# A selective-scan kernel: softplus intermediates in PSUM, diagonals in portions, side work at other steps

### What is the reference?

```python
x_dbl = jnp.einsum('bkdl,kcd->bkcl', xs, xproj_w)
dts, Bs, Cs = (x_dbl[:, :, :R], x_dbl[:, :, R:R + N], x_dbl[:, :, R + N:])
delta = jax.nn.softplus(jnp.einsum('bkrl,kdr->bkdl', dts, dt_w) + dt_b[None, :, :, None])
A = -jnp.exp(A_logs)
...
def step(h, inp):
    u_t, d_t, B_t, C_t = inp
    h = jnp.exp(d_t[..., None] * A) * h + (d_t * u_t)[..., None] * B_t[:, :, None, :]
    return (h, jnp.einsum('bkdn,bkn->bkd', h, C_t))
```

### What was edited?

s = 1 + e and Ln(s) are written to the PSUM pair ST, in which TensorE had put v, instead of to duT and du. ST is then held until the sum is done (sum_done) and not only until relu. VectorE's two corrections, which were one stage, are two (3 and 5), Ln is stage 4, GpSimd's work stage 6 and the turn to duT stage 7; in a chain that begins at step b they stand at b + 1 (1, 2, 3), b + 2 (5, 6) and b + 3 (4: ScalarE runs ahead). ScalarE's waits on the last readers of duT and du go away or move to the turn. A state's diagonal is made in two portions of four pieces at two successive steps, over ten steps from the second step of the last tile. GpSimd multiplies by C first and then makes du B for the step three ahead (before: du B for two ahead, then C).

```diff
--- before.py
+++ after.py
@@ -179,7 +179,6 @@
         z_loaded = count("z_loaded", 0, 16, 0)
         st_full = count("st_full", 0, U0, U1)
         dts_done = count("dts_done", 0, K, K)
-        relu_done = count("relu_done", 0, K * 3, K * CT)
         bt_done = count("bt_done", 0, K, K)
         diag_made = count("diag_made", 0, K * NH * ND, K * NH * ND)
         turn_done = count("turn_done", 0, 3, CT)
@@ -238,18 +237,18 @@
                     plan.setdefault(p, []).append((*what, stages))
             return plan
 
-        def chain(b, *later):
-            return (b, 0), (b + 1, 1), (b + 2, 2, 3, 4), (b + 3, 5), (b + 9, 6)
-
-        LAST = ((("delta", 2), chain(30)),
-                (("next rows",), ((41, 0), (42, 1), (43, 2), (44, 3), (45, 4))), (("next bt",), ((46, 0), (47, 1))))
-        PLAN_3 = planned((("delta", 0), chain(8)), (("delta", 1), chain(19)), *LAST)
-        FIRST_3 = planned((("delta", 1), ((24, 0, 1), (25, 2, 3, 4), (26, 5), (31, 6))), *LAST)
-        TURN_3 = planned((("turn", 0), ((13, 0), (14, 1))), (("turn", 1), ((23, 0), (24, 1))),
-                         (("turn", 2), ((34, 0), (35, 1))))
+        def chain(b, turned):
+            return (b, 0), (b + 1, 1, 2, 3), (b + 2, 5, 6), (b + 3, 4), (turned, 7)
+
+        NEXT = ((("next rows",), ((42, 0), (43, 1), (44, 2), (45, 3), (46, 4))), (("next bt",), ((47, 0, 1),)))
+        PLAN_3 = planned((("delta", 0), chain(8, 17)), (("delta", 1), chain(19, 28)), (("delta", 2), chain(30, 39)), *NEXT)
+        FIRST_3 = planned((("delta", 1), ((24, 0, 1, 2, 3, 5), (25, 4, 6), (31, 7))),
+                          (("delta", 2), chain(32, 40)), *NEXT)
+        TURN_3 = planned((("turn", 0), ((14, 0), (15, 1))), (("turn", 1), ((25, 0), (26, 1))),
+                         (("turn", 2), ((36, 0), (37, 1))))
         PLAN_2 = planned((("rows",), ((1, 0), (2, 1), (3, 3), (4, 4))), (("bt",), ((5, 0), (6, 1))),
-                         (("delta", 0), ((8, 0, 1), (9, 2, 3, 4), (10, 5), (15, 6))),
-                         (("delta", 1), ((16, 0, 1), (17, 2, 3, 4), (18, 5), (23, 6))))
+                         (("delta", 0), ((8, 0, 1, 2, 3), (9, 4, 5, 6), (15, 7))),
+                         (("delta", 1), ((16, 0, 1, 2, 3), (17, 4, 5, 6), (23, 7))))
         TURN_2 = planned((("turn", 0), ((13, 0, 1),)), (("turn", 1), ((21, 0, 1),)))
 
         def side_work(T, s):
@@ -277,7 +276,7 @@
                 rows(0, stage)
             for stage in range(2):
                 bt(0, stage)
-            for stage in range(7):
+            for stage in range(8):
                 delta_of(0, 0, stage)
 
         def scans(T, step, ahead=0, after=lambda s: None, **do):
@@ -311,8 +310,8 @@
 
             units = dict(rows=lambda k, stage: stage or unit(("rows", k), dts_done, k + 1),
                          bt=lambda k, stage: stage or unit(("bt", k), bt_done, k + 1),
-                         delta=lambda k, tile, stage: unit(("delta", k, tile), relu_done, k * T + tile + 1)
-                         if stage == 0 else unit(("duT", k, tile), duT_done, k * T + tile + 1) if stage == 6 else None,
+                         delta=lambda k, tile, stage: unit(("delta", k, tile), sum_done, k * T + tile + 1)
+                         if stage == 0 else unit(("duT", k, tile), duT_done, k * T + tile + 1) if stage == 7 else None,
                          turn=lambda k, tile, stage: stage or unit(("turn", tile), turn_done, tile + 1))
             at_start(T, units["rows"], units["bt"], units["delta"])
             scans(T, lambda s: None, **units)
@@ -474,7 +473,7 @@
 
                 def delta_of(k, tile, stage):
                     i, d = k * T + tile, delta[0:P, tile, :]
-                    if stage == 5:
+                    if stage == 6:
                         e.wait_ge(rem_done.sem, I.at(rem_done, i + 1))
                         e.wait_ge(sum_done.sem, I.at(sum_done, i + 1))
                         e.tensor_tensor(out=d, in0=d, in1=sp_e[0:P, :], op=ALU.subtract)\
@@ -500,18 +499,16 @@
                                     op=ALU.mult).then_inc(mul1_done.sem, 1)
 
                 def step(s):
-                    times_b(s + 2)
-                    if KIND[s % NB] != "D":
-                        return
-                    g, k, nh, tile, n = place(T, s)
-                    if tile == 0:
-                        e.wait_ge(row_loaded[1][n].sem, row_at(I, k, nh, 1, n))
-                    h_ = h[0:P, upto("D", s) % X_SLOTS, :]
-                    e.wait_ge(scan_done.sem, I.at(scan_done, s + 1))
-                    e.tensor_tensor(out=h_, in0=h_, in1=bc[0:P, 1, n, :], op=ALU.mult).then_inc(mulc_done.sem, 1)
+                    if KIND[s % NB] == "D":
+                        g, k, nh, tile, n = place(T, s)
+                        if tile == 0:
+                            e.wait_ge(row_loaded[1][n].sem, row_at(I, k, nh, 1, n))
+                        h_ = h[0:P, upto("D", s) % X_SLOTS, :]
+                        e.wait_ge(scan_done.sem, I.at(scan_done, s + 1))
+                        e.tensor_tensor(out=h_, in0=h_, in1=bc[0:P, 1, n, :], op=ALU.mult).then_inc(mulc_done.sem, 1)
+                    times_b(s + 3)
 
                 at_start(T, idle, idle, delta_of)
-                times_b(0)
                 times_b(1)
                 scans(T, step, rows=idle, bt=idle, delta=delta_of, turn=idle)
 
@@ -614,24 +611,21 @@
                             e.wait_ge(du_done.sem, I.at(du_done, i - T + 1))
                             e.wait_ge(exp_done.sem, I.at(exp_done, last))
                         e.activation(sp_e[0:P, :], bank2(ST, P), ACT.Abs, bias=bias).then_inc(abs_done.sem, 1)
-                        e.activation(delta[0:P, tile, :], bank2(ST, P), ACT.Relu, bias=bias)\
-                            .then_inc(relu_done.sem, 1)
+                        e.activation(delta[0:P, tile, :], bank2(ST, P), ACT.Relu, bias=bias)
                     if stage == 1:
                         e.wait_ge(abs_done.sem, I.at(abs_done, i + 1))
                         e.activation(sp_e[0:P, :], sp_e[0:P, :], ACT.Exp, scale=-1.0).then_inc(e_done.sem, 1)
                     if stage == 2:
                         e.wait_ge(e_done.sem, I.at(e_done, i + 1))
+                        e.activation(bank2(ST, P), sp_e[0:P, :], ACT.Identity, bias=one[0:P, 0:1])\
+                            .then_inc(s_done.sem, 1)
+                    if stage == 4:
+                        e.wait_ge(rem_done.sem, I.at(rem_done, i + 1))
+                        e.activation(bank2(ST, P), bank2(ST, P), ACT.Ln).then_inc(ln_done.sem, 1)
+                    if stage == 7:
+                        e.wait_ge(st_full.sem, I.at(st_full, I.unit[("duT", k, tile)] + 1))
                         if k >= 1:
                             e.wait_ge(dbt_done.sem, I.at(dbt_done, upto("D", last)))
-                        e.activation(duT[0:P, tile, :], sp_e[0:P, :], ACT.Identity, bias=one[0:P, 0:1])\
-                            .then_inc(s_done.sem, 1)
-                    if stage == 3:
-                        e.wait_ge(s_done.sem, I.at(s_done, i + 1))
-                        if k >= 1:
-                            e.wait_ge(mul1_done.sem, I.at(mul1_done, upto("O", last)))
-                        e.activation(du[0:P, tile, :], duT[0:P, tile, :], ACT.Ln).then_inc(ln_done.sem, 1)
-                    if stage == 6:
-                        e.wait_ge(st_full.sem, I.at(st_full, I.unit[("duT", k, tile)] + 1))
                         e.activation(duT[:, tile, :].rearrange("p (c d) -> p c d", c=TOK)[:, :, 0:P],
                                      bank2(ST).rearrange("p (c d) -> p c d", c=TOK)[:, :, 0:P], ACT.Copy)\
                             .then_inc(duT_done.sem, 1)
@@ -644,16 +638,19 @@
                                      bank2(ST, P).rearrange("p (w c q) -> p c q w", w=WW, c=TOK), ACT.Copy)\
                             .then_inc(turn_done.sem, 1)
 
-                def diagonal(blk, n):
+                def diagonal(blk, j, part, parts):
 
                     k, nh = divmod(blk, NH)
-                    if blk:
-                        e.wait_ge(dbt_done.sem, I.at(dbt_done, upto("D", (blk * T - 1) * NB + n + 1)))
-                    e.wait_ge(bt_done.sem, I.at(bt_done, k + 1))
-                    for c in range(TOK):
+                    n = D_N[j]
+                    if part == 0:
+                        if blk:
+                            e.wait_ge(dbt_done.sem, I.at(dbt_done, upto("D", (blk * T - 1) * NB + n + 1)))
+                        e.wait_ge(bt_done.sem, I.at(bt_done, k + 1))
+                    for c in range(part, TOK, parts):
                         ins = e.activation(bc[:, 0, n, 128 * c:128 * c + 128], ident[:, :], ACT.Identity,
                                            scale=BT[:, k % 2, c, nh * NB + n:nh * NB + n + 1])
-                    ins.then_inc(diag_made.sem, 1)
+                    if part == parts - 1:
+                        ins.then_inc(diag_made.sem, 1)
 
```

(25 more changed lines are left out.)

### What did one profiled run look like?

The page is one execution under the profiler, slowest core; times in us unless marked ns, Lnnn a source line. Parts: engine busy times, 40 slices in busy tenths (PEclk is TensorE's granted clock), DMA queues, the critical chain, the costliest instruction groups (busy, mean ns, idle before and its releaser), DMA issues.

```text
span 33642.0 us, 438571 instructions
## 1 busy us (share of the span) xinstructions
PE 25268.5 (75%) x160128; PEld 20680.9 (61%) x160128; DVE 23997.4 (71%) x15664; ACT 17080.7 (51%) x25670; POOL 19990.2 (59%) x8397
## 2 busy tenths in 40 slices
PE   7777777777777777777777777777777777777777
PEld 6666566656665666666666666666656665666656
DVE  7777677767776777677767777777767776777777
ACT  5555454545544545455544555555445554545555
POOL 6655555555555555555556666655555555555666
PEclk8888888888888888888888888888888888888888
DMA  2111111111111111111111111111111111111222
GB/s 70 61 64 63 61 63 58 64 61 63 64 60 64 61 60 64 60 64 61 59 67 57 62 61 64 64 64 64 57 67 61 60 64 60 64 60 61 66 73 72
DMA packets 684090, 2111.39 MB, mean 63 GB/s; under 512 B 64545, under 2 KB 222746, under 8 KB 672454
## 3 DMA queue, kind: packets, MB, share of 16 engines
q1 hardware_dynamic: 681718, 2080.62, 18.2%
HBM read 1943.00 MB, written 140.51 MB: 62 GB/s over the span
## 4 chain that ended last, share of the span: by engine, by line
issue 37%; POOL 33%; PE 17%; DVE 7%; ACT 5%; DMA 1%; POOLq 0%; DVEq 0%; SPq 0%; ACTq 0%
POOL h L511 15%; POOL db L499 14%; POOL delta L480 3%; PE ps L966 3%; PE ps L1046 2%; PE ps L1052 2%; DVE ps L817 2%; PE ps L935 2%; DVE delta L802 2%; PE ps L895 1%; PE ps L915 1%; PE ps L1033 1%; PE ps L980 1%; DVE h L812 1%; PE ps L942 1%
## 5 line engine op out<-in xcount | busy, mean ns | idle before, releaser
L511 POOL TENSOR_TENSOR h<-h,bc 128x1024 f32<-128x1024 f32 (+1 forms) x4640 | 11154.1, 2409 | 7430.3 <-DVE h L812 7428.1
L966 PE MATMUL ps<-bc,duT 128*128 128x128 f32 (+1 forms) x74240 | 10752.3, 306 | 4251.1 <-DVE h L812 2521.0
L966 PEld LDWEIGHTS ps<-bc,duT 128*128 128x128 f32 (+1 forms) x74240 | 10020.2, 215 | 4882.1 <-DVE h L812 2881.9
L812 DVE TENSOR_TENSOR_SCAN h<-h,ps 128x1024 f32<-128x1024 f32 (+1 forms) x4640 | 10566.0, 2281 | 3324.8 <-PE ps L966 3078.7
L817 DVE TENSOR_TENSOR_SCAN ps<-ps,db 128x1024 f32<-128x1024 f32 (+1 forms) x2784 | 6355.9, 2283 | 2094.9 <-ACT ps L680 1353.9
L499 POOL TENSOR_TENSOR db<-du,bc 128x1024 f32<-128x1024 f32 (+1 forms) x2784 | 6579.8, 2363 | 6.6 <-POOL du L485 6.6
L680 ACT ACTIVATE h<-delta,A 128x1024 f32<-128x1024 f32 (+1 forms) x4640 | 5225.5, 1139 | 847.4 <-PE ps L980 829.7
L680 ACT ACTIVATE ps<-delta,A 128x1024 f32<-128x1024 f32 (+1 forms) x2784 | 3101.2, 1114 | 3758.8 <-DVE h L812 1958.2
L980 PE MATMUL ps<-ident,h 128*128 128x128 f32 (+1 forms) x37120 | 4811.5, 278 | 181.8 <-ACT yT L664 89.5
L980 PEld LDWEIGHTS ps<-ident,h 128*128 128x128 f32 (+1 forms) x37120 | 4280.5, 145 | 1065.5 <-issue 774.5
L664 ACT ACTIVATE yT<-ps 128x1024 f32<-128x1024 f32 (+1 forms) x920 | 929.4, 1010 | 6579.4 <-PE ps L980 5741.3
(11 more groups left out here) (91 smaller groups left out, 17176.9 us busy)
## 6 DMA issues: line engine op xcount, KB each, us to landing
bc<-rows_parked SPq DMA_DIRECT2D x3168, 512.0 KB, 4.8
bc<-rows_parked SPq DMA_DIRECT2D x352, 384.0 KB, 4.6
z_parked<-bc SPq DMA_DIRECT2D x36, 1536.0 KB, 5.1
bc<-z_parked SPq DMA_DIRECT2D x36, 1536.0 KB, 8.1
x_between<-bc SPq DMA_DIRECT2D x72, 768.0 KB, 5.7
bc<-x_between SPq DMA_DIRECT2D x40, 768.0 KB, 4.8
x_next<-x_between SPq DMA_DIRECT2D x36, 768.0 KB, 4.7
rows_parked<-bcr SPq DMA_DIRECT2D x160, 128.0 KB, 5.1
```

The lines of the kernel that those rows point to most:

```text
L511: e.tensor_tensor(out=h_, in0=h_, in1=bc[0:P, 1, n, :], op=ALU.mult).then_inc(mulc_done.sem, 1)
L812: e.tensor_tensor_scan(backward(h_, k), backward(h_, k), backward(pair, k), 0.0, ALU.mult, ALU.add).then_inc(scan_done.sem, 1)
L966: ins = e.matmul(ps[0:P, 2 * (s % 2) + c // 4, 128 * (c % 4):128 * (c % 4) + 128], duT[:, tile, 128 * c:128 * c + P], bc[:, 0, n, 128 * c: ...
```

### How long did it take before?

| | before |
|---|---|
| median of 3 runs | 33619.21 us (33618.5 to 33634.33) |
| profiled execution: time, span | 33643.75 us, 33642.0 us |
| PE, PEld busy | 25268.5 us (75%), 20680.9 us (61%) |
| DVE busy | 23997.4 us (71%) |
| ACT busy | 17080.7 us (51%) |
| POOL busy | 19990.2 us (59%) |
| mean granted TensorE clock | 0.879 of full speed |

### What happened to the run time?

The kernel now needs 6.7% less time.

The changed kernel takes 31377.17 us (median of 4 runs, 31376.86 to 31379.04), the kernel before 33626.04 us (4 runs). The ratio is 0.9331, 95% interval 0.9315 to 0.9347: 6.7% faster, 2,249 us.

What follows compares the result with a forecast made beforehand. VectorE was taken to set the scan's pace without being kept busy. Terms 710 + 430 + 216 - 160 gave about 1,200 us off 33,619: 32,420 us predicted, range 31,700 to 33,300.

Steps and rivals of the forecast that it cites:

- the price of this stretch, 216 us: Scan stretch with the next direction's rows and five diagonals: should win 2 us, 108 times, 216 us.
- GpSimd's sooner delta work had no price: GpSimd in the softplus chain: total work stays, product order changes only around the delta work; no term in the sum.
- VectorE's corrections get fast with an operand in PSUM: VectorE's two softplus steps: from 1.57 and 2.42 us to about 1.23 each, 464 times, 710 us won.
- Portions of the diagonals and an earlier start: 37.1 us stretch, softplus and five diagonals: 4 of 10.3 us VectorE idle time removed, 108 times, 430 us.
- Softplus of tiles 1 and 3: Softplus stretches without the diagonals: no term of their own beyond the faster VectorE softplus steps.
- The late logarithm: Ln one step later on ScalarE, VectorE's sum waiting for it: 1.5 us, 108 times, minus 160 us.
- GpSimd's multiplication by C ahead of du B: GpSimd's products in the scan: order kept except around the delta work, total work unchanged; no term in the sum.
- The strongest way to the other side: VectorE's sum waits for Ln in all 464 tiles, some 4 us each, 1,850 us: 34,100 us; slower given 0.09.

### Why the forecast had the direction and missed the size

The kernel went from 33,626 to 31,377 us, 2,249 us; the forecast was about 1,200 us, 32,420. No single part makes the gain. With one part at a time put back into the changed kernel, it lost 627 us (softplus intermediates in SBUF), 463 us (GpSimd's delta work one step later), 411 us (whole diagonals), 369 us (rows and turn of B one step sooner). These sum to 1,870; the other 380 us, by difference only, belong to the remaining moves of the softplus stages and to what the parts do for each other. The parts do not simply add: softplus of tile 1 in the last direction gained 3.7 us, and SBUF intermediates put back take 2.6 of it and late delta work 3.7.

The outright main cause: VectorE sets the pace of the scan, and the change took 722 us of slow work and 1,544 us of idle time out of it. Of the idle time 1,484 us is the wait for TensorE's products (3,079 to 1,595 us) and 457 us the wait for GpSimd's du B (741 to 284), less a new wait of 567 us for the logarithm. By place, the largest piece is the stretch of eight states that holds the next direction's rows, the turn of B and five diagonals: 7.5 us shorter, 108 times, about 810 us of the 2,249. The step of the forecast that failed most is the price of this stretch, 216 us; the second is that GpSimd's sooner delta work had no price.

Point by point (a stretch runs from one eviction of y to the next, eight states; tile 1, 2 or 3 names the tile whose softplus stands in it; a state of kind D has its du B from TensorE, one of kind O from GpSimd):

- **VectorE's corrections get fast with an operand in PSUM, worth 710 us: right.** The two groups went from 1.57 and 2.42 us to 1.22 and 1.28, 695 us less in all; with SBUF operands put back the kernel took 32,004 us, 627 more. In the kernel before one sees the collision: a correction with two SBUF inputs and a GpSimd product overlap, and both are long. The correction ahead of them had started 0.16 us before the product and took its 1.20 us.

```profile
15509.82 1.20 DVE L798 SCALAR_TENSOR_TENSOR sp_e<-duT,sp_e 128x1024 f32<-128x1024 f32 x1
...
15509.98 3.25 POOL L511 TENSOR_TENSOR h<-h,bc 128x1024 f32<-128x1024 f32 x1 [1.01 <-DVE h L812]
...
15510.94 3.38 DVE L802 SCALAR_TENSOR_TENSOR delta<-du,ln_one,delta 128x1024 f32<-128x1024 f32 x1
```

  The product ends at 15513.23 (15509.98 + 3.25) and the correction at 15514.32 (15510.94 + 3.38), 1.1 us later, a little less than an undisturbed correction takes (1.27 us in the mean of the 212 that met no GpSimd instruction). The other 252 of these 464 corrections met one and took 3.38 us in the mean. In the changed kernel none of the 928 corrections took over 1.29 us, though 680 of them overlap a GpSimd instruction. The Trainium skill, "SBUF — State Buffer", section "SBUF: two separate sides", says that a VectorE operation with two SBUF inputs and a GpSimd operation that reads SBUF take a shared port pair in turns, the one that starts first holding it for the whole instruction. The trace agrees with it here.

- **Portions of the diagonals and an earlier start take 4 of the 10.3 us of VectorE's idle time out of the softplus-and-diagonals stretch of tile 2, 430 us in all: near in size, wrong in the cause.** The stretch went from 37.1 to 32.8 us, but 1.4 of these 4.3 us are the faster corrections; idle time fell from 10.3 to 7.4 us, 2.9 us, or about 310 us in all. And the portions are not the cause: alone they left the stretch at 36.4 to 36.8 us, and the new steps of the chain alone brought it to 34.4 to 34.9. The wait for ScalarE's copy to duT behind a bundle of diagonals, to which the forecast put the idle time, was 1.00 us. The longest wait was for GpSimd's du B, which stood behind 4.7 us of delta work; after the change it is 1.27 us (first line before, second after):

```profile
15568.47 2.30 DVE L817 TENSOR_TENSOR_SCAN ps<-ps,db 128x1024 f32<-128x1024 f32 x1 [3.40 <-POOL db L499]
...
15316.43 2.30 DVE L811 TENSOR_TENSOR_SCAN ps<-ps,db 128x1024 f32<-128x1024 f32 x1 [1.27 <-POOL db L498]
```

- **The stretch with the next direction's rows and five diagonals (the rows stretch) gives 2 us, 108 times, 216 us: the step that failed most.** In the mean of the 36 images it went from 31.1, 30.8 and 30.5 us in the three directions to 23.7, 23.1 and 23.1, 7.5 us each, about 810 us in all. The forecast counted ScalarE's busy time and did not follow who waits for whom: TensorE stood 5.03 us before the turn of B, waiting for ScalarE's copy of dts, with the product for VectorE's next scan behind it in program order, and VectorE lost 6.41 us at one place. Two parts cure it together: the portions let the copy come sooner, and the shift by one step puts TensorE's wait where the state that follows is of kind O. In the mean of all 108 the stretch took 30.8 us before, 27.7 with the portions alone, 25.8 with the whole change but for the portions, 27.2 with the whole change but for the shift, and 23.3 with both.

- **Softplus of tiles 1 and 3 had no term beyond the faster corrections: wrong.** These stretches went from 30.5 to 26.8 and from 30.8 to 27.4 us. The corrections' own busy time is 1.5 us less for each tile. GpSimd's sooner delta work was given no price at all; with it a step later the stretches of tile 1 became 3.7 and 7.5 us longer in the two directions compared and the kernel took 31,840 us, 463 more. In tile 2 the stretches became 3.0 and 3.6 us shorter, in that kernel with du B ahead of the delta work, so the sooner step is not a gain everywhere.

- **The late logarithm costs 160 us: right sign, too small.** VectorE's wait for it is 567 us (328 of 464 times, 1.7 us each): 1.5 us was the right length, and the count of 108, one tile of three, was too low. The strongest way to the other side took it as 4 us in all 464 tiles; that did not come.

- **GpSimd's multiplication by C ahead of du B for three steps on, in place of du B for two on: no price, right as far as it was read.** With the pattern DODDODDO both orders give the same sequence of products at the changed kernel's steps in the 128-channel layers' regular directions; only beside delta work of each image's first direction and in the closing layer does it differ. Where the delta work stands a step later, the order does matter, in tiles 2 and 3. It was not run by itself.

How much of TensorE's shorter products is its clock stays open: the granted clock rose from 0.879 to 0.912 of full speed and the mean of one product matmul fell from 306 to 293 ns, but no run held the clock while the waits changed. The 1,484 us can contain both. The two do not always go together: with rows and turn of B at their old steps VectorE's wait for the products was 2,283 us in place of 1,595, at the same mean granted clock of 0.912.

### What carries over to other kernels?

Where engines work in order, follow each long wait of the pacing engine back through the others' programs: the piece that blocks it can be side work with nothing to do with it, and moving that by one step, to a place where the next item does not need that engine, was worth about as much here (369 us) as making ScalarE's bundles shorter (411 us). Price a change of side work by stretch, busy time against length on the pacing engine; a clear stretch next to it shows about what can be won. Placing in PSUM an intermediate that VectorE reads beside a busy GpSimd was worth 627 us here.

### What did the runs show of the hardware that was not expected?

- A VectorE operation over 128 x 1024 float32 that reads two SBUF tensors took 1.20 to 1.28 us where it met no GpSimd instruction and up to 3.40 us where it did, and 252 of GpSimd's multiplications by C took 3.2 to 3.3 in place of 2.36 us. With one operand in PSUM it took 1.22 and 1.28 us in the mean of 464, at most 1.29, GpSimd running or not, and no multiplication by C took over 2.42 us, which makes up most of the 230 us by which GpSimd is less busy.
- During 4.60 us of idle time in the changed kernel's tile 2 stretch TensorE's granted clock fell from 1.00 to 0.50, the lower of its two levels (1.2 and 2.4 GHz), and the next product shows it: sixteen matmuls in 3.78 us, against 2.05 us where the granted clock was 1.00. After 1.57 us of idle time in the tile 1 stretch the clock stayed at 1.00 and the product took 2.05 us.

```profile
15309.06 3.78 PE L960 MATMUL ps<-bc,duT 128*128 128x128 f32 x16 [4.60 <-DVE h L806]
```

  A wait so can make a longer wait behind it. In the rows stretch the two go together: granted clock 0.83 and 30.94 us before, 1.00 and 23.08 us after.
